# Another order of the projection pieces around the attention units, with value products one unit after their turned probabilities

### Which function is being tuned?

```python
def layer(x, adj, Wq, bq, Wk, bk, Wv, bv, Wf, bf):        # 6 heads of 64
    q = _heads(x @ Wq + bq); k = _heads(x @ Wk + bk); v = _heads(x @ Wv + bv)
    scores = jnp.einsum('bhqd,bhkd->bhqk', q, k) / np.sqrt(64)
    bias = jnp.where(adj, 0.0, -9e15)[:, None]
    probs = jax.nn.softmax(scores + bias, axis=-1)
    ctx = merge_heads(jnp.einsum('bhqk,bhkd->bhqd', probs, v))
    return _layernorm(x + ctx @ Wf + bf)
```

### What does the change do?

It reorders the tables of pieces, so that the order of instructions on PE, ACT and DVE changes. Each unit now has three places for pieces: after the scores, after the turned probabilities of the unit before, and after the value product. The value product on PE is that of unit u-1, no longer of u-2, and stands one piece (or none) behind the transposes of the same unit. In unit 5 the first two x pieces lie in different banks. ACT takes part of the exponentials, then the first piece, then the rest. Turned probabilities have four slots in SBUF where they had two, and the residual has one slot where it had two; the last two pairs take it from `x_raw`. The normalisation of a finished pair is one unit earlier, and so are its moments. Among the first pieces, v2 and v3 move ahead of q2 and k2, and the second unit's scores ahead of the next pair's x. The amount of arithmetic is the same.

```diff
@@ -89,34 +89,43 @@
     WORK = [
-        [("q", 1, 0, 0), ("k", 1, 0, 1)],
-        [("o", -2, 2, 0), ("o", -2, 3, 1), ("v", 1, 0, 0)],
-        [("v", 1, 1, 0), ("v", 1, 2, 1), ("v", 1, 3, 0)],
-        [("q", 1, 1, 1), ("k", 1, 1, 0)],
-        [("q", 1, 2, 1), ("k", 1, 2, 0)],
-        [("x", 2, 0, 1), ("x", 2, 1, 0), ("x", 2, 2, 1), ("o", -1, 0, 0), ("o", -1, 1, 1)],
+        ([("q", 1, 0, 0)], [("k", 1, 0, 1)], [("o", -2, 1, 0)]),
+        ([("o", -2, 2, 1)], [("o", -2, 3, 0)], []),
+        ([("q", 1, 1, 1)], [("k", 1, 1, 0)], [("v", 1, 0, 1)]),
+        ([("v", 1, 1, 0)], [("v", 1, 2, 1)], []),
+        ([("q", 1, 2, 1)], [("k", 1, 2, 0)], [("v", 1, 3, 1)]),
+        ([("x", 2, 0, 0), ("x", 2, 1, 1)], [("o", -1, 0, 0)], [("x", 2, 2, 1)]),
     ]
+    WORK_BEFORE_LAST = WORK[:3] + [
+        ([("v", 1, 1, 0)], [], []),
+        ([("q", 1, 2, 1)], [("k", 1, 2, 0)], []),
+        ([], [("o", -1, 0, 1)], []),
+    ]
+    WORK_LAST = [
+        ([("v", 0, 2, 1)], [("v", 0, 3, 0)], []),
+        ([("o", -2, 1, 1)], [("o", -2, 2, 0)], []),
+        ([("o", -2, 3, 1)], [("o", -1, 0, 0)], []),
+        ([], [("o", -1, 1, 1)], []),
+        ([], [("o", -1, 2, 0)], []),
+        ([], [("o", -1, 3, 1)], []),
+    ]
     FIRST = [("x", 0, 0, 5), ("x", 0, 1, 6), ("x", 0, 2, 7),
-             ("q", 0, 0, 0), ("k", 0, 0, 1), ("q", 0, 1, 2), ("k", 0, 1, 3), ("v", 0, 0, 4), ("v", 0, 1, 0),
-             ("q", 0, 2, 1), ("k", 0, 2, 2), ("v", 0, 2, 0), ("v", 0, 3, 2),
-             ("x", 1, 0, 1), ("x", 1, 1, 0), ("x", 1, 2, 1)]
+             ("q", 0, 0, 0), ("k", 0, 0, 1), ("q", 0, 1, 2), ("k", 0, 1, 3),
+             ("v", 0, 0, 4), ("v", 0, 1, 0), ("v", 0, 2, 1), ("v", 0, 3, 2),
+             ("q", 0, 2, 3), ("k", 0, 2, 4),
+             ("x", 1, 0, 0), ("x", 1, 1, 1), ("x", 1, 2, 0)]
     LAST_BANKS = (0, 5, 6, 7)
-    WORK_BEFORE_LAST = [[("q", 1, 0, 0), ("k", 1, 0, 1)], [("o", -2, 2, 0), ("o", -2, 3, 1)],
-                        [("q", 1, 1, 0), ("k", 1, 1, 1)], [("o", -1, 0, 0), ("q", 1, 2, 1)],
-                        [("k", 1, 2, 0), ("o", -1, 1, 1)], [("o", -1, 2, 0), ("v", 1, 0, 1)]]
-    WORK_LAST = [[("o", -2, 3, 0), ("v", 0, 1, 1)], [("v", 0, 2, 0), ("v", 0, 3, 1)], [("o", -1, 0, 0)],
-                 [("o", -1, 1, 1)], [("o", -1, 2, 0)], [("o", -1, 3, 1)]]
-    def work(i, u):
+    def work(i, u, at):
         table = WORK
         if isinstance(i.m, int):
             table = {PAIRS - 2: WORK_BEFORE_LAST, PAIRS - 1: WORK_LAST}.get(i.off, WORK)
-        for kind, ahead, n, bank in table[u]:
+        for kind, ahead, n, bank in table[u][at]:
             j = i.plus(ahead)
             if not isinstance(i.m, int) or 0 <= j.off < PAIRS:
                 yield kind, j, n, bank
@@ -166,10 +175,11 @@
         low_col = sb("low_col", [P, UNITS * TILES], F32)
         sum_col = sb("sum_col", [P, UNITS * TILES], F32)
         inv_col = sb("inv_col", [P, UNITS * TILES], F32)
-        probs_t = sb("probs_t", [P, 2, 2, 512], F32)
+        probs_t = sb("probs_t", [P, 4, 2, 512], F32)
         ctx_high = sb("ctx_high", [P, 2, C, N], F32R)
         ctx_low = sb("ctx_low", [P, 2, C, N], F32R)
-        resid = sb("resid", [P, 2, T, D], F32)
+        resid = sb("resid", [P, T, D], F32)
         y_sb = sb("y_sb", [P, 2, T, D], F32)
         stats = sb("stats", [P, T, 6], F32)
         mean_var = sb("mean_var", [P, T, 2], F32)
@@ -177,7 +187,7 @@
         rstd = sb("rstd", [P, T], F32)
-        w_raw = [y_sb[:, 0, 0:C], y_sb[:, 1, 0:C], resid[:, 0, 0:C],
+        w_raw = [y_sb[:, 0, 0:C], y_sb[:, 1, 0:C], resid[:, 0:C],
                  v_sb[:, 1, 1:1 + C]]
         score_bank = [psum(f"score_bank{n}") for n in range(3)]
...
@@ -246,6 +256,16 @@
             return j.count(16 * STACK_DMAS, 16 * STACK_DMAS)
+        def turned_slot(i, u):
+            return (2 * i.par + u) % 4
+        def residual(j, t):
+            if isinstance(j.m, int) and j.off >= PAIRS - 2:
+                return x_raw[:, j.par, t]
+            return resid[:, t]
         def flat_slot(j, n):
             return (j.par + n) % 2
@@ -269,8 +289,8 @@
             def load_resid(j):
-                hold(sp, y_ready, j.plus(-2).count(T, T))
-                sp.dma_start(resid[:, j.par], x_rows[j.number()]).then_inc(resid_loaded[j.par], 16)
+                hold(sp, y_ready, j.plus(-1).count(T, T))
+                sp.dma_start(resid[:], x_rows[j.number()]).then_inc(resid_loaded, 16)
             def stack_heads(j, c):
@@ -296,13 +316,16 @@
                     load_x(i.plus(2))
                 if not peeled or i.off + 1 < PAIRS:
                     load_adj(i.plus(1))
-                if not peeled or i.off >= 1:
-                    load_resid(i.plus(-1))
-                if not peeled or i.off + 1 < PAIRS:
-                    for c in range(C):
-                        stack_heads(i.plus(1), c)
+                follows, ends = peeled and i.off == 0, peeled and i.off == PAIRS - 1
+                if not ends:
+                    stack_heads(i.plus(1), 0)
+                    if not follows:
+                        load_resid(i.plus(-1))
+                    stack_heads(i.plus(1), 1)
                 if not peeled or i.off >= 2:
                     store(i.plus(-2))
+                if not ends:
+                    stack_heads(i.plus(1), 2)
             load_x(Pair(0, 0))
             sp.dma_start(w_raw[WK], weights[WK]).then_inc(w_loaded[WK], 16)
...
@@ -378,23 +399,20 @@
             def turn(i):
                 peeled = isinstance(i.m, int)
+                ends = peeled and i.off == PAIRS - 1
                 for u in range(UNITS):
-                    if u == 4 and (not peeled or i.off >= 2):
+                    scale_probs(i, u)
+                    if u < 2 and not ends:
+                        build_mask(i.plus(1), u)
+                    if u < 2 and ends:
+                        add_bias(i.plus(-1), 2 * u)
+                        add_bias(i.plus(-1), 2 * u + 1)
+                    if u == 2 and (not peeled or i.off >= 2):
                         make_rstd(i.plus(-2))
-                    scale_probs(i, u)
-                    if u < 2 and (not peeled or i.off + 1 < PAIRS):
-                        build_mask(i.plus(1), u)
-                    last = peeled and i.off == PAIRS - 1
-                    at = 1 if last else 2
-                    if u in (at, at + 1) and (not peeled or i.off >= 1):
-                        add_bias(i.plus(-1), 2 * (u - at))
-                        add_bias(i.plus(-1), 2 * (u - at) + 1)
-                    if last and u in (3, 4):
-                        if u == 3:
-                            pool.wait_ge(x_turned, i.count(C, C))
-                        add_bias_last(2 * u - 6)
-                        add_bias_last(2 * u - 5)
+                    if u in (3, 4) and (not peeled or i.off >= 1):
+                        j = i if ends else i.plus(-1)
+                        add_bias(j, 2 * u - 6)
+                        add_bias(j, 2 * u - 5)
             nc.gpsimd.memset(ident[:], 0.0).then_inc(ident_zero, 1)
             nc.gpsimd.memset(neg_half[:], -0.5).then_inc(const_ready, 1)
...
@@ -429,10 +447,11 @@
             def copy_turned(i, u):
-                wait(act, pv_done, i.count(UNITS, u - 1))
+                wait(act, pv_done, i.count(UNITS, u - 3))
                 for h in range(2):
                     act.wait_ge(p_turned, i.count(2 * UNITS, 2 * u + h + 1))
-                    nc.scalar.copy(probs_t[:, u % 2, h], turned_bank[h][:]).then_inc(pt_ready, 1)
+                    nc.scalar.copy(probs_t[:, turned_slot(i, u), h], turned_bank[h][:]).then_inc(pt_ready, 1)
             def context_high(i, c):
                 act.wait_ge(pv_done, i.count(UNITS, 2 * c + 2))
@@ -468,24 +487,39 @@
             def turn(i):
                 follows = not isinstance(i.m, int) or i.off >= 1
+                def take_all(u, at):
+                    for piece in work(i, u, at):
+                        take(*piece)
                 for u in range(UNITS):
-                    pieces = list(work(i, u))
-                    if follows or u >= 2:
-                        exps(i, u)
-                    for piece in pieces[:1]:
-                        take(*piece)
-                    if u >= 2 or (u and follows):
+                    begun = not follows and u < 2
+                    if u == 5:
+                        exps(i, u, (0,))
+                        for piece, tile in zip(work(i, u, 0), (1, 2)):
+                            take(*piece)
+                            exps(i, u, (tile,))
+                        rest = range(1 + len(list(work(i, u, 0))), TILES)
                         copy_turned(i, u - 1)
-                    elif follows:
-                        copy_turned(i.plus(-1), UNITS - 1)
-                    for piece in pieces[1:2]:
-                        take(*piece)
-                    if u in (3, 5):
+                        exps(i, u, rest)
+                    else:
```

(94 more changed lines are left out.)

### Where does the old version spend its time?

The page is one execution under the profiler, slowest core; times in us unless marked ns, Lnnn a source line. Parts: engine busy times, 40 slices in busy tenths (PEclk is TensorE's granted clock), DMA queues, the critical chain, the costliest instruction groups (busy, mean ns, idle before and its releaser), DMA issues.

```text
span 789.5 us, 15416 instructions
## 1 busy us (share of the span) xinstructions
PE 731.4 (93%) x4512; PEld 609.0 (77%) x4512; DVE 390.1 (49%) x1316; ACT 441.1 (56%) x1222; POOL 283.0 (36%) x522
## 2 busy tenths in 40 slices
PE   5789999999999999999999999999998999999995
PEld 4577777878778787787878878777887878777884
DVE  3143535463644536355464554446544464456457
ACT  3345766565746556465655555466563664655662
POOL 0212342524424234252432434134341442525273
PEclk9989999999999999999999999999999999999998
DMA  7765947295573936629376382944929368276603
GB/s 216 160 154 131 231 96 191 60 230 138 134 205 65 252 80 155 188 63 247 80 189 178 85 236 56 242 114 102 244 50 254 84 139 227 65 196 146 161 2 120
DMA packets 67029, 117.70 MB, mean 149 GB/s; under 512 B 16672, under 2 KB 42400, under 8 KB 66976
## 3 DMA queue, kind: packets, MB, share of 16 engines
q1 hardware_dynamic: 66576, 116.56, 58.9%
q10 hardware_dynamic: 400, 0.59, 0.2%
HBM read 29.04 MB, written 12.58 MB: 53 GB/s over the span
## 4 chain that ended last, share of the span: by engine, by line
PE 77%; ACT 8%; issue 7%; DVE 5%; DMA 1%; SPq 1%; DVEq 0%; ACTq 0%; POOL 0%; POOLq 0%
PE proj_bank L665 48%; PE score_bank L683 11%; PE ctx_bank L713 9%; PE turned_bank L696 8%; ACT probs L427 3%; ACT xt_high L453 2%; ACT probs_t L435 2%; DVE xt_low L574 1%; DVE probs L535 1%; DMA x_raw<-in_x_dram 1%; DVE qk_flat L580 1%; PE ctx_bank L665 1%; DVE stats L597 0%; ACT qk_flat L463 0%; DMA qk_stack<-qk_flat 0%
## 5 line engine op out<-in xcount | busy, mean ns | idle before, releaser
L350 POOL TENSOR_SCALAR probs<-probs,inv_col 128x256 f32<-128x256 f32 x384 | 176.5, 479 | 445.6 <-DVE inv_col L543 445.6
L427 ACT ACTIVATE probs<-probs,low_col 128x256 f32<-128x256 f32 x384 | 190.7, 498 | 196.4 <-DVE low_col L535 196.4
L535 DVE CUSTOM_DVE_ANT_0 probs<-score_bank,mask 128x256 f32<-128x256 f32 x384 | 140.3, 421 | 137.8 <-PE score_bank L683 110.9
L683 PEld LDWEIGHTS score_bank<-qk_stack 128*128 128x128 f32 x768 | 100.0, 189 | 24.3 <-issue 21.8
L683 PE MATMUL score_bank<-qk_stack 128*128 128x256 f32 x768 | 112.9, 290 | 3.5 <-DMA qk_stack<-qk_flat 3.0
L713 PE MATMUL ctx_bank<-probs_t,v_sb 128*64 128x256 f32 x760 | 103.0, 392 | 0.0
L435 ACT COPY probs_t<-turned_bank 128x512 f32<-128x512 f32 x192 | 101.0, 576 | 3.2 <-PE turned_bank L696 3.1
L696 PE MATMUL turned_bank<-ident,probs 128*128 128x128 f32 x768 | 99.6, 272 | 0.2 <-POOL probs L350 0.2
L696 PEld LDWEIGHTS turned_bank<-ident,probs 128*128 128x128 f32 x768 | 89.2, 140 | 7.4 <-POOL probs L350 0.4
L665 PE MATMUL proj_bank<-xt_high,w_high 128*128 128x512 f32 x279 | 85.4, 415 | 1.4 <-ACT xt_high L453 1.4
L665 PE MATMUL proj_bank<-w_high,ctx_high 128*128 128x384 f32 x180 | 65.7, 365 | 19.4 <-DVE xt_low L574 10.2
(11 more groups left out here) (99 smaller groups left out, 923.5 us busy)
## 6 DMA issues: line engine op xcount, KB each, us to landing
qk_stack<-qk_flat SPq DMA_DIRECT2D x96, 384.0 KB, 4.0
qk_stack<-qk_flat SPq DMA_DIRECT2D x288, 128.0 KB, 3.8
x_raw<-in_x_dram SPq DMA_DIRECT2D x16, 768.0 KB, 6.4
resid<-in_x_dram SPq DMA_DIRECT2D x15, 768.0 KB, 7.2
out_dram<-y_sb SPq DMA_DIRECT2D x15, 768.0 KB, 4.8
adj_raw<-in_adj_dram SPq DMA_DIRECT2D x16, 128.0 KB, 6.1
out_dram<-y_sb SPq DMA_DIRECT2D x4, 192.0 KB, 2.0
y_sb<-in_L_gnn_Wq_dram ACTq DMA_DIRECT2D x1, 576.0 KB, 6.7
```

Source lines behind the costliest of these rows:

```text
L350: nc.gpsimd.tensor_scalar(tile, tile, inv_col[:, at:at + 1], 1.0, ALU.mult, ALU.mult).then_inc(scaled, 1)
L427: nc.scalar.activation(tile, tile, ACT.Exp, bias=low_col[:, at:at + 1], scale=-1.0, accum_out=sum_col[:, at:at + 1]).then_inc(exp_done, 1)
L535: nc.vector.tensor_tensor_reduce(out=probs[:, u % 2, k], in0=score_bank[(2 * u + h) % 3][:, q * S:(q + 1) * S], in1=mask[:, i.par, (u % 2) ...
L683: mm = nc.tensor.matmul(banks[h][:, q * S:(q + 1) * S], qk_stack[:, c, h, 0, rows], qk_stack[:, c, h, part, keys], start=part == 1, stop=p ...
```

### How long did it take before?

| | |
|---|---|
| median of 3 runs | 794.24 us (793.38 to 796.64) |
| profiled execution, its own time | 791.31 us |
| its span | 789.5 us |
| PE / PE weight load busy | 731.4 us (93%) / 609.0 us (77%) |
| ACT / DVE / POOL busy | 441.1 (56%) / 390.1 (49%) / 283.0 us (36%) |
| PE busy in the first 50 us | 33.2 us, granted clock 0.90 |
| PE busy from 90 to 690 us | 570.1 of 600 us, granted clock 0.99 |
| PE busy in the last 49.5 us | 41.0 us |
| PE waits in the first 50 us | 7.3 us for x, 3.0 us for the stacked q and k, and those in the rows below |
| mean of one: exponential of a tile, copy of one turned bank | 498 ns, 576 ns |
| PE in the chain of waits | 77% of the span |

### What did the forecast say?

PE was taken to bound the kernel, so waits were summed: unit 5 -10, head -7, tail +6, loop ends +15 to 20, giving +4 to +9 us. Forecast 799 us, 80% range 783 to 811.

### Did it help?

Slower: a run takes 1.0% more time than it did.

| | before | after |
|---|---|---|
| median | 794.31 us (793.38 to 796.64) | 802.82 us (801.36 to 804.08) |
| ratio to before | | 1.0102 (95% interval 1.0074 to 1.0131) |
| span of the profiled execution | 789.5 us | 799.6 us |
| PE busy | 731.4 us | 735.2 us |
| PE busy from 90 to 690 us | 570.1 us, clock 0.99 | 565.0 us, clock 0.97 |

The account below looks back on a forecast made before the run.

Parts of the forecast that it names:

- The loop's ends: End of each loop iteration: PE waits 4.7 instead of 1.8 us for ACT's copies, 15 us on in five ends.
- perhaps 1 us: At each loop end: perhaps some 1 us more for a lower clock after the idle stretch.
- The added 0.5 us for DVE's later last work: At each loop end: 0.5 us more wait, since x2's low part, DVE's last work of an iteration, ends later.
- Unit 5: Unit 5, with unit 3's 0.25 us: waits of 1.0 instead of 1.7 us a pair, about 10 us off in 14 pairs.
- The o piece's wait: In unit 5: o still waits for x0's low part, about 0.55 us.
- The head: Kernel's start: v2, v3 fill a 3.0 us wait and most of a 4.3 us wait goes, 7 us off.
- the two large waits: In the head: 3.0 us for stacked q and k, and one of 4.3 us.
- The tail: Units with one piece or none: about 1.0 us in each of four, 1.8 us in another, 6 us on.
- The way to the other side: DVE's gap at the loop's end is shorter or elsewhere: the 15 us fall away, about 783 us; chance of faster 0.32.

### Why was the prediction right?

**The main cause.** The kernel became slower at the five ends between loop iterations. In each of them DVE issues nothing for 4.4 us in the mean after its last work, and ACT for 7.1 us but for one exponential (with ACT's copies moved to the head of the iteration it is 7.1 us without one). The change puts a value product there whose input ACT has still to copy; PE waits 5.0 us for it, where it waited 1.8 us for the low part of q one piece later, and then runs at about half clock for some 5 us. A pair with such an end takes 52.6 us and not 49.2 us, +17.0 us for five. The pairs without one are 1.4 us faster, -9.7 us for seven. Two runs separate the halves of the change: the order of the pieces without the nearer value product took 779.5 us (before: 792.8 us beside it), the nearer value product without the new order 837.1 us. A third shows the place: with two ends instead of five the changed kernel took 780.3 us, 22.6 us less.

The value product isn't all of it. With the new order alone an end already costs 4.8 us over a pair without one (3.5 us of wait for the low part of q and a lower clock behind it), against 2.5 us before and 7.3 us in the changed kernel: about half of what the change adds at an end comes with each half. And of the 20.6 us of span that the nearer value product costs on the new order (799.6 - 779.0), 12.3 us lie at the five ends, 3.5 us in the first two turns, 2.9 us in the last two and 1.9 us in all pairs.

**The loop's ends** were forecast as 4.7 us of wait instead of 1.8 (4.1 and 0.5 are 4.6; the slip is nothing), 15 us, and perhaps 1 us each for the clock. The wait measured 5.0 us. The clock cost more than "perhaps 1 us": the value product took 0.9 us longer than at full clock and the output piece behind it 3.0 us (229.36 to 232.34) instead of 1.57, 2.3 us in all. Against the other pairs of its own kernel an end costs 7.3 us after (52.63 - 45.33) and 2.5 us before (49.24 - 46.72), 4.8 us more, 24 us for five. I had 15 to 20. One reason was wrong in kind: I read the late copies as the stalled DVE's doing, by way of the exponentials. With the copies put ahead of the exponentials the value product still waited 2.9 us and an end still cost 6.5 us and not 5.2, because ACT stands still itself. (The kernel took 809.3 us and not the 792 us expected; the most of that is another matter, since the pairs without an end became 0.55 us longer and the first two turns 3.2 us.) In the trace of before this can't be seen: ACT's 9.5 us of idle time there is put down to DVE, which ended last:

```profile
226.25 0.51 ACT L427 ACTIVATE probs<-probs,low_col 128x256 f32<-128x256 f32 x1 [9.52 <-DVE low_col L535]
```

The added 0.5 us for DVE's later last work did not come either; its gap was 4.5 us there and not 5.3, and a gap of 0.9 us on ACT took its place.

The Trainium skill ("Runtime: NRT & Kernel Launch", section Instruction fetch mechanics) says that a taken branch whose target isn't in the small window of loaded instructions forces a fetch before execution goes on. The trace agrees as far as it goes: the gaps stand only where an iteration ends, five times with two pairs in a loop and at two places with four. That fetching fills them was not measured, and why the engines stand still there is open.

**Unit 5.** The forecast was 1.0 us of waits a pair instead of 1.7 us, 10 us off. The o piece's wait came as said (0.48 us for 0.55), but the value product in unit 5 did not wait, and that of unit 3 waited 0.17 us once: 0.5 us a pair. The size was off, the mechanism right: pairs at full clock went from 46.5 to 45.3 us, and a part of the gain is one I had not seen. The two waits of before, 1.7 us together, now and then dropped PE's clock, and such a pair took 48.05 us; with the new order no pair without a loop end did. It happened in three of the 12 pairs before (two of them with a loop end), 1.55 us each, and in six of 12 when four pairs of the same kernel made an iteration. This is a likely reason why the kernel before varies from 787.5 to 799.4 us between runs, with its granted clock.

**The head.** The forecast was 7 us off; 1.1 us came. The step that failed is that only the two large waits were counted, and nothing for the units behind them. The waits did go: the projection of the second pair's first q starts at 39.8 us and not at 49.5, although a wait of 3.3 us for x was left. Nearly all of these 9.7 us were lost again by the third turn. The first two turns lack most of the o pieces, and in a unit with so little other work for PE the nearer value product waits, 2.3 us at 78.8 us and 3.0 us at 94.0 us. The second stretch shows it, the scores, the transposes and then 3.0 us of nothing:

```profile
88.87 1.22 PE L720 MATMUL score_bank<-qk_stack 128*128 128x256 f32 x8
89.93 1.03 PE L733 MATMUL turned_bank<-ident,probs 128*128 128x128 f32 x8
94.00 1.08 PE L750 MATMUL ctx_bank<-probs_t,v_sb 128*64 128x256 f32 x8 [3.04 <-ACT probs_t L454]
```

With the value product two units behind again this head was 3.5 us shorter (122.1 and not 125.5 us to the third turn's scores). Before the transposes of the second unit there is a wait of 2.0 us for POOL as well, and the granted clock from 50 to 90 us was 0.91 and not 1.00.

**The tail.** The forecast was 6 us on, for five units with one piece or none; 4.0 us came. Three value products waited, one in the turn before the last for 1.73 us and two in the last for 1.46 and 1.00 us:

```profile
735.11 1.08 PE L750 MATMUL ctx_bank<-probs_t,v_sb 128*64 128x256 f32 x8 [1.73 <-ACT probs_t L454]
...
771.77 1.08 PE L750 MATMUL ctx_bank<-probs_t,v_sb 128*64 128x256 f32 x8 [1.46 <-ACT probs_t L454]
...
777.47 1.08 PE L750 MATMUL ctx_bank<-probs_t,v_sb 128*64 128x256 f32 x8 [1.00 <-ACT probs_t L454]
```

**The sum.** The terms -10 - 7 + 6 + 15 to 20 became -17 (1.4 us in each of 12 pairs) - 1 + 4 + 24 (4.8 us at each of five ends), +10 us of span and +8.5 us in the medians. The forecast of 799 us was 4 us low: the ends cost more and the head gave nearly nothing, while the pairs gained more and the tail lost less. Terms that were off by 2 to 9 us, two each way, nearly cancelled, so that the small error of the total is partly luck; the mechanism of the largest one, a value product that waits for late copies at a loop's end, was right. The way to the other side that it named, a gap at the loop's end that is shorter or lies elsewhere, did not happen: DVE's gap was there in all five, only 0.8 us shorter.

### What carries over to other kernels?

The first units after a loop's back edge are a place of their own: here the other engines issued nothing for 4 to 8 us (DVE the shorter, ACT the longer time), and the bounding engine needs work there that waits for none of them. A consumer placed just behind its producer cost almost nothing here where PE had other pieces to do between them, and 1 to 5 us where it had few or where the producer stood still, so a change of distance has to be checked at the loop's ends, the head and the tail, and not only in the steady pair. When a change has two halves, run each alone: here the new order alone gave 1.8% and the nearer value product alone took 5.6%, which the 1.0% of both together hides. They don't add up either: on the new order the nearer value product took 3.0% (779.5 to 802.8 us); it does not wait in unit 5 there, where it waits 2.55 us on the old one.

### What did the hardware show that I had not expected?

- ACT's gap at a loop end is longer than DVE's, 7.1 us after its last work against 4.5, and the profile of before hides it, since a wait that ends last on DVE is put down to DVE. It can be split: in the new order with the value product two units behind, ACT issued one exponential at 218.75 us, 5.5 us after its last work, and then nothing for 2.1 us.
- PE had no such gap with two pairs in an iteration. With four it had one at each of the two ends, of up to 4.0 us in the changed order and 0.8 us in the old one; why PE only then is open.
- Two idle stretches of 0.9 and 0.8 us, close together, can be followed by about 3 us at the lower clock (265.6 to 269 us in the kernel before, matmuls of 0.52 us instead of 0.34), though most pairs with the same waits kept the full clock. The Trainium skill ("TensorE: Matmul & The Clock Gate", Part 1) says that the throttled clock is the default and that activity releases it, which fits; what makes one pair differ from the next was not tried.
